# Another order, bank assignment and set of waits for the interleaved stages of an encoder tower

## The diff under test

- `SKEW` goes from 8 to 9: `gather` stays at tile offset 0 and every other stage of the first block moves one further, so that a gather is issued one tile earlier against its use; the gathers alternate between two semaphores.
- The order of stages in `body` is new on GpSimd, TensorE, ScalarE and VectorE; most stages sit elsewhere in the list, and the PSUM areas are laid over the banks anew, with the waits that this asks for.
- GpSimd's two normalisations of heads 8 to 11 are each cut into two instructions of two heads.
- `spr21`, the spread of 64 rows of keys into `kb2_hi`, reads PSUM in place of the SBUF copy.
- The late weights are loaded after the first x is made; the experts' weights (6 MB) after the store of tile 1's h, and the zero rows after that of tile 5.

```diff
 ROWS = ("bv", "bo", "b2", "gamma1", "beta1", "gamma2", "beta2")
 VB = 8
 KEEP = 20
-SKEW = 8
+SKEW = 9
...
         ps = ctx.enter_context(nc.psum_tensor("ps", [P, 8, 512], F32))
-        SA = [ps[:, 0, :], ps[:, 1, :], ps[:, 5, 0:2 * P], ps[:, 6, 0:2 * P]]
-        SA_AB = ps[:, 0:2:1, :]
+        SA = [ps[:, 1, :], ps[:, 2, :], ps[:, 5, 0:2 * P], ps[:, 6, 0:2 * P]]
+        SA_AB = ps[:, 1:3:1, :]
         SA_CD = ps[:, 5:7:1, 0:2 * P]
-        SB = [ps[:, 0, :], ps[:, 1, :], ps[:, 2, 0:2 * P], ps[:, 3, 0:2 * P]]
-        SB_AB = ps[:, 0:2:1, :]
-        SB_CD = ps[:, 2:4:1, 0:2 * P]
-        XT = ps[:, 3, 0:2 * P]
-        QA = ps[:, 6, 0:2 * P]
-        KB = ps[:, 5, 0:P + D]
-        PT0 = ps[:, 4, :]
-        PT1 = ps[:, 6, :]
-        PT2 = ps[:, 7, :]
-        OO = ps[:, 7, 0:2 * P]
-        YY = ps[:, 7, 0:D]
-        H1T = ps[:, 7, 0:2 * P]
-        FA = ps[:, 2, 0:3 * P]
-        FB = ps[:, 3, 0:3 * P]
-        ZZ = ps[:, 2, 0:D]
-        XNT = ps[:, 4, 0:2 * P]
-        QA2 = ps[:, 2, 0:2 * P]
-        KB2 = ps[:, 0, 0:P]
+        SB = [ps[:, 5, :], ps[:, 6, :], ps[:, 3, 0:2 * P], ps[:, 4, 0:2 * P]]
+        SB_AB = ps[:, 5:7:1, :]
+        SB_CD = ps[:, 3:5:1, 0:2 * P]
+        XT = ps[:, 0, 0:2 * P]
+        QA = ps[:, 1, 0:2 * P]
+        KB = ps[:, 0, 0:P + D]
+        PT0 = ps[:, 0, :]
+        PT1 = ps[:, 7, :]
+        PT2 = ps[:, 2, :]
+        OO = ps[:, 3, 0:2 * P]
+        YY = ps[:, 4, 0:D]
+        H1T = ps[:, 2, 0:2 * P]
+        FA = ps[:, 4, 0:3 * P]
+        FB = ps[:, 7, 0:3 * P]
+        ZZ = ps[:, 3, 0:D]
+        XNT = ps[:, 0, 0:2 * P]
+        QA2 = ps[:, 3, 0:2 * P]
+        KB2 = ps[:, 4, 0:P]
         TOK = ps[:, 3, 0:3 * P]
-        P2T0 = ps[:, 7, :]
-        P2T1 = ps[:, 4, :]
-        P2T2 = ps[:, 1, :]
-        AA = ps[:, 7, 0:NG * P]
-        UU = ps[:, 4, 0:D]
-        X2T = ps[:, 1, 0:2 * P]
-        LG = ps[:, 5, 0:E]
-        RANK = ps[:, 4, 0:E]
-        COUNT = ps[:, 4, E:2 * E]
+        P2T0 = ps[:, 1, :]
+        P2T1 = ps[:, 7, :]
+        P2T2 = ps[:, 3, :]
+        AA = ps[:, 1, 0:NG * P]
+        UU = ps[:, 7, 0:D]
+        X2T = ps[:, 7, 0:2 * P]
+        LG = ps[:, 2, 0:E]
+        RANK = ps[:, 2, 0:E]
+        COUNT = ps[:, 2, E:2 * E]
...
             for dst, src in CONSTS:
                 sp.dma_start(dst, src).then_inc(consts_in, 16)
+            sp.wait_ge(x_ready, 1)
             for dst, src in LATE:
                 sp.dma_start(dst, src).then_inc(late_in, 16)
-            sp.wait_ge(zeros_ready, 3)
-            sp.dma_start(regions[E * R:E * R + SPARE * P, :].rearrange("(s p) w -> p s w", p=P),
-                         zero_rows[:]).then_inc(spare_out, 16)
-            for n in range(U):
-                sp.dma_start(out[TOKENS + 2 * n * P:TOKENS + 2 * (n + 1) * P, :].rearrange("(s p) d -> p s d", p=P),
-                             zero_rows[:, 2 * n:2 * n + 2, 0:D]).then_inc(spare_out, 16)
-            sp.wait_ge(x_ready, 1)
-            sp.dma_start(m1_sb[:], m1).then_inc(moe_in, 16)
-            sp.dma_start(m2_sb[:], m2).then_inc(moe_in, 16)
+            def load_expert_weights():
+                sp.dma_start(m1_sb[:], m1).then_inc(moe_in, 16)
+                sp.dma_start(m2_sb[:], m2).then_inc(moe_in, 16)
+
+            def fill_spare_rows():
+                sp.wait_ge(zeros_ready, 3)
+                sp.dma_start(regions[E * R:E * R + SPARE * P, :].rearrange("(s p) w -> p s w", p=P),
+                             zero_rows[:]).then_inc(spare_out, 16)
+                for n in range(U):
+                    sp.dma_start(out[TOKENS + 2 * n * P:TOKENS + 2 * (n + 1) * P, :].rearrange("(s p) d -> p s d", p=P),
+                                 zero_rows[:, 2 * n:2 * n + 2, 0:D]).then_inc(spare_out, 16)
...
             for t in range(T):
                 store_h2(t)
+                if t == 1:
+                    load_expert_weights()
+                if t == 5:
+                    fill_spare_rows()
             sp.wait_ge(zeros_ready, 3)
             sp.wait_ge(filled_out, 1)
...
                 if t > 1:
                     pool.wait_ge(res_ready, t - 1)
                 pool.indirect_dma_start(xg[:, t % 2, :], None, emb, bass.IndirectOffsetOnAxis(ap=idx_sb[:, t:t + 1], axis=0)
-                                        ).then_inc(rows_in, 16)
+                                        ).then_inc(rows_in[t % 2], 16)
             def embed(t):
-                pool.wait_ge(rows_in, 16 * (t + 1))
+                pool.wait_ge(rows_in[t % 2], 16 * (t // 2 + 1))
                 if t > 0:
                     pool.wait_ge(xT_ps, t)
                 pool.tensor_tensor(x[:], xg[:, t % 2, :], pe_sb[:], ALU.add).then_inc(x_ready, 1)
...
                     pool.wait_ge(h2_out, 16 * (t - 15))
                 pool.tensor_tensor(hrow(t), xg[:, t % 2, :], pebo_sb[:], ALU.add).then_inc(res_ready, 1)
-            def norm2(t):
+            def norm2a(t):
                 pool.wait_ge(r2_ready, t + 1)
-                pool.tensor_tensor(prob[:, 8:12, :], prob[:, 8:12, :], rsum[:, 8:12, None].broadcast_to([P, 4, P]),
-                                   ALU.mult).then_inc(pn2_ready, 1)
+                pool.tensor_tensor(prob[:, 8:10, :], prob[:, 8:10, :], rsum[:, 8:10, None].broadcast_to([P, 2, P]),
+                                   ALU.mult).then_inc(pn2a_ready, 1)
+
+            def norm2b(t):
+                pool.wait_ge(pn2a_ready, t + 1)
+                pool.tensor_tensor(prob[:, 10:12, :], prob[:, 10:12, :], rsum[:, 10:12, None].broadcast_to([P, 2, P]),
+                                   ALU.mult).then_inc(pn2b_ready, 1)
...
-            def norq2(t):
+            def norq2a(t):
                 pool.wait_ge(rq2_ready, t + 1)
-                pool.tensor_tensor(prob2[:, 8:12, :], prob2[:, 8:12, :], rsum2[:, 8:12, None].broadcast_to([P, 4, P]),
-                                   ALU.mult).then_inc(qn2_ready, 1)
+                pool.tensor_tensor(prob2[:, 8:10, :], prob2[:, 8:10, :], rsum2[:, 8:10, None].broadcast_to([P, 2, P]),
+                                   ALU.mult).then_inc(qn2a_ready, 1)
+
+            def norq2b(t):
+                pool.wait_ge(qn2a_ready, t + 1)
+                pool.tensor_tensor(prob2[:, 10:12, :], prob2[:, 10:12, :], rsum2[:, 10:12, None].broadcast_to([P, 2, P]),
+                                   ALU.mult).then_inc(qn2b_ready, 1)
...
             pool.memset(zero_rows[:, :, D + 1:W], 1.0).then_inc(zeros_ready, 1)
             def body(i):
...
                 if i > 0:
                     at(i, 0, gather)
...
-                if i > 0:
-                    at(i, 0, embed)
...
+                at(i, 9, ids)
+                at(i, 9, sc1)
+                at(i, 6, norq2a)
+                at(i, 6, norq2b)
+                at(i, 7, eps3)
+                at(i, 5, eps2)
+                at(i, 7, pow3)
+                at(i, 5, pow2)
+                if i > 1:
+                    at(i, 1, embed)
+                at(i, 9, sc0)
+                at(i, 1, res)
+                at(i, 3, pow0)
+                at(i, 4, pow1)
+                at(i, 5, spr20)
+                at(i, 2, norm2a)
+                at(i, 2, norm2b)
+                at(i, 3, h1b)
             pool.wait_ge(zeros_ready, 3)
...
             def qkv_full(t):
                 pe_.wait_ge(xT_ready, t + 1)
                 if t > 0:
-                    pe_.wait_ge(pT1_ready, t)
-                if t > 5:
-                    pe_.wait_ge(lg_ready, t - 5)
+                    pe_.wait_ge(pT0_ready, t)
                 lo, hi = xT_sb[:, 0:P], xT_sb[:, P:2 * P]
                 pe_.matmul(QA[:, 0:P], wqkv_sb[:, 0:P], lo, start=True, stop=False, skip_group_check=True)
                 pe_.matmul(KB[:, 0:P], wqkv_sb[:, P:2 * P], hi, start=True, stop=False, skip_group_check=True)
...
                 return mm
             def s(t):
-                pe_.wait_ge(v_ready, t + 1)
+                pe_.wait_ge(kbd_hi_ready, t + 1)
                 if t > 3:
-                    pe_.wait_ge(p2T2_ready, t - 3)
+                    pe_.wait_ge(q1_ready, t - 3)
                 band_scores(SA, qT[:, 0, :], qT[:, 1, :], kbd_lo, kbd_hi).then_inc(s_ps, 1)
...
             def pT0(t):
+                pe_.wait_ge(xT_ready, min(t + 2, T))
                 transposed_heads(PT0, prob, 0).then_inc(pT0_ps, 1)
             def pT1(t):
-                pe_.wait_ge(p2_ready, t + 1)
                 pe_.wait_ge(pn01_ready, t + 1)
+                if t > 3:
+                    pe_.wait_ge(p2T1_ready, t - 3)
                 transposed_heads(PT1, prob, 1).then_inc(pT1_ps, 1)
             def pT2(t):
-                pe_.wait_ge(pn2_ready, t + 1)
+                pe_.wait_ge(pn2b_ready, t + 1)
                 if t > 0:
                     pe_.wait_ge(h1T_ready, t)
+                if t > 4:
+                    pe_.wait_ge(filled_ready, t - 4)
                 transposed_heads(PT2, prob, 2).then_inc(pT2_ps, 1)
             def o(t):
                 pe_.wait_ge(pT2_ready, t + 1)
```

(219 more changed lines are left out.)

95 lines of the change are left out of this document (2 added, 93 removed).

## The program it belongs to

```python
def tok(tokens):                     # first block
    x = emb[tokens] + pos_encoding
    q, k, v = heads(x @ wq + bq), heads(x @ wk + bk), heads(x @ wv + bv)
    w = softmax(q @ k.T / sqrt(16))
    h1 = layer_norm(x + (w @ v) @ wo + bo, gamma1, beta1)     # eps added to the deviation
    return layer_norm(h1 + relu(h1 @ w1 + b1) @ w2 + b2, gamma2, beta2)

def attn(x):                         # second block, x is the plain layer norm of h
    Q, K = x @ Wq.T, x @ Wk.T        # 12 heads of 16
    A = softmax(betas * (Q @ K.T))
    return A @ (K @ Wq) + A.T @ (Q @ Wk)      # per head, summed over heads

def ffn(x):                          # third block, x is the plain layer norm of h
    logits = x @ router_w.T
    p, idx = top_k(softmax(logits), 2)
    p = p / (1 + 0.1 * (softmax(logits).sum(0) - 1) + 0.01)[idx];  p = p / p.sum()
    return sum_k p_k * (silu(x @ w1[idx_k]) @ w2[idx_k])

h = tok(x);  h = h + attn(norm(h));  h = h + ffn(norm(h))
```

## Where the time went without the edit

| | before |
|---|---|
| median of the runs | 1705.52 us |
| profiled execution, its own time | 1704.15 us |
| its span | 1702.3 us |
| TensorE busy | 1605.3 us (94%) |
| VectorE busy | 1360.4 us (80%) |
| ScalarE busy | 1115.6 us (66%) |
| GpSimd busy | 951.7 us (56%) |
| busy from 100 to 700 us: TensorE, VectorE, ScalarE, GpSimd | 582.84, 549.11, 496.27, 338.38 us |
| busy from 1280 to 1702 us: TensorE, VectorE | 411.09, 245.75 us |
| start of VectorE's xn instruction in two successive tiles | 602.13 and 620.92 us |

### Its profile

One profiled execution on the slowest core, in us unless ns is written; L12 is line 12 of the kernel. 1 busy time (PEld: TensorE's weight loads), 2 busy tenths in 40 slices (PEclk: granted clock), 3 DMA queues, 4 the chain that ended last, 5 costly groups with the idle time before them and its releaser, 6 DMA issues.

```text
span 1702.3 us, 51507 instructions
## 1 busy us (share of the span) xinstructions
PE 1605.3 (94%) x17594; PEld 1444.9 (85%) x17594; DVE 1360.4 (80%) x4649; ACT 1115.6 (66%) x4627; POOL 951.7 (56%) x1313
## 2 busy tenths in 40 slices
PE   4899999999999999999999999999869999999997
PEld 3788888888888888888888888888759999999997
DVE  3689899999989998998899999989765666666664
ACT  3688888888888888887888888888623222222221
POOL 3345555555555555555555555555533666666666
PEclk8999999999999999999999999999979999999999
DMA  8000100000010001000100000000013444444443
GB/s 274 8 11 24 28 21 21 26 26 21 20 27 24 21 23 28 21 21 23 28 21 21 26 26 21 21 26 23 21 50 70 69 68 66 66 65 67 66 66 38
DMA packets 63816, 67.89 MB, mean 40 GB/s; under 512 B 9858, under 2 KB 59523, under 8 KB 63363
## 3 DMA queue, kind: packets, MB, share of 16 engines
q0 software_dynamic: 28800, 32.85, 11.9%
q1 hardware_dynamic: 34242, 32.05, 6.5%
q10 hardware_dynamic: 576, 0.41, 0.1%
HBM read 30.02 MB, written 35.27 MB: 38 GB/s over the span
## 4 chain that ended last, share of the span: by engine, by line
PE 66%; DVE 25%; DMA 4%; issue 2%; ACT 2%; POOL 1%; POOLq 0%; DVEq 0%
PE ps L901 9%; PE ps L728 7%; PE ps L881 6%; PE ps L711 5%; DVE prob L1154 5%; PE ps L654 4%; PE ps L667 4%; PE ps L690 4%; PE ps L888 4%; PE ps L797 3%; DVE kb_hi L1247 3%; PE ps L719 3%; DMA out<-prob,dest 3%; DVE h L1195 2%; DVE imp L1325 2%; PE ps L622 2%
## 5 line engine op out<-in xcount | busy, mean ns | idle before, releaser
L942 ACT ACTIVATE prob<-ps,nmax 128x128 f32<-128x128 f32 x1536 | 548.4, 397 | 42.2 <-DVE nmax L1143 42.2
L942 ACT ACTIVATION_READ_ACCUMULATOR prob<-ps,nmax 128x1 f32 x1536 | 362.6, 236 | 0.0
L604 POOL DMA_INDIRECT out<-prob,dest x136 | 227.8, 1675 | 46.1 <-issue 26.2
L667 PE MATMUL ps<-id_sb,prob 128*128 128x128 f32 x1536 | 229.1, 280 | 20.1 <-DVE prob L1154 13.4
L1143 DVE TENSOR_REDUCE nmax<-ps 128x8 f32<-128x1024 f32 (+1 forms) x256 | 240.9, 942 | 8.6 <-PE ps L654 8.6
L1070 ACT ACTIVATE prob<-ps 128x512 f32<-128x512 f32 x102 | 60.8, 596 | 276.4 <-PE ps L888 276.4
L667 PEld LDWEIGHTS ps<-id_sb,prob 128*128 128x128 f32 x1536 | 184.1, 146 | 37.0 <-ACT prob L942 17.9
L1154 DVE TENSOR_TENSOR prob<-prob,rsum 128x1024 f32<-128x1024 f32 x128 | 157.3, 1229 | 0.3
L933 ACT ACTIVATE probT<-ps 128x512 f32<-128x512 f32 x192 | 117.3, 612 | 57.5 <-PE ps L667 57.5
L728 PE MATMUL ps<-w_sb,hid 128*128 128x192 f32 x768 | 135.7, 327 | 0.5 <-ACT hid L982 0.5
L602 POOL TENSOR_TENSOR ptick_sb<-half_sb 128x1 f32<-128x1 f32 x136 | 67.5, 496 | 120.2 <-DVE prob L1503 93.8
(11 more groups left out here) (238 smaller groups left out, 4870.2 us busy)
## 6 DMA issues: line engine op xcount, KB each, us to landing
xr<-regions SPq DMA_DIRECT2D x136, 100.5 KB, 2.6
m_sb<-in_m SPq DMA_DIRECT2D x2, 3072.0 KB, 15.8
out<-h_ring SPq DMA_DIRECT2D x64, 96.0 KB, 1.6
out<-prob,dest POOLq DMA_INDIRECT x136, 3.9
regions<-xs,slot POOLq DMA_INDIRECT x128, 2.7
w_sb<-in_w SPq DMA_DIRECT2D x2, 576.0 KB
xg<-in_emb,idx_sb POOLq DMA_INDIRECT x64, 3.5
regions<-zero_rows SPq DMA_DIRECT2D x1, 804.0 KB, 5.6
```

The costliest lines, as they stand in the source:

```text
L604: pool.indirect_dma_start(out, bass.IndirectOffsetOnAxis(ap=dest[n][:, 0:1], axis=0), yo[:, n % 4, :], None, compute_op=ALU.add).then_inc( ...
L667: mm = pe_.transpose(dst[:, n * P:(n + 1) * P], src[:, 4 * part + n, :], id_sb[:])
L942: e = act.activation(dst[:, h, :], bank[:, n * P:(n + 1) * P], ACT.Exp, bias=nm[:, h:h + 1], accum_out=ls[:, h:h + 1])
```

## Expected

The prediction took TensorE and VectorE together to bound the steady stretch through a chain of waits. From 1705.5 us it took 19 and 6 us off and added 2, giving 1682 us, with a range of 1656 to 1716 us.

## On the chip

The edit saved 2.5% of the run time.

The changed kernel takes 1661.01 us (four runs, 1659.94 to 1662.24) against 1704.47 us before (four runs, 1703.37 to 1706.81): a ratio of 0.9747, 95% interval 0.9735 to 0.9758, 43 us less.

The account below looks back on a forecast made before the run.

Parts of the forecast that it names:

- What bounds the tile: In the steady tiles TensorE and VectorE bound together; TensorE waits at the transpose of h, 0.55 us a tile.
- The two operations as the carriers: On VectorE's path to h, kb_hi read from PSUM gives 0.39 us and halved GpSimd normalisations perhaps 0.4 us by imp.
- The size: In the steady tiles, 0.3 us of TensorE's 0.55 us wait is won, 19 us in 64 tiles.
- The start: In the first 100 us, gathers issued a tile ahead, with the expert weights out of their way, give 6 us.
- The expert weights near 100 us: Near 100 us the expert weights' loads meet gathers and scatters, charged at 2 us.
- The other side: New banks make TensorE wait on ScalarE's copies or exponentials, 0.55 us a tile more: 1736 us; chance of slower 0.20.

## Afterwards

### Why the prediction was right, and where it was not

The main cause of the 43 us is that TensorE no longer waits for h, VectorE's result at the end of its stretch of instructions from z (its sum after the second feed-forward product) to h (the first layer norm). It was forecast as the place of the gain. Before, TensorE's matmuls idled 23.1 us in 42 tiles there, 0.55 us a tile; after, TensorE is busy 600.00 of 600 us. 0.55 us in 63 tiles is 35 us of the 45 us that the tower lost between its first and its last z. The rest is a second cause that was not forecast: TensorE's own list is 0.2 us a tile shorter, as two stages of one array shape now stand side by side; 0.19 us in 63 tiles is 12 us. The two make 2 us more than the 45, as the first and last tiles are not steady.

The forecast was the sum of 19 us less in the tower, 6 us less at the start and 2 us more near 100 us: 1682 us, 21 us above the measured 1661. The tower gave 45 us, the start and the stretch near 100 us nothing, and the tower's end and the experts cost 3 us more. So the direction came out by the mechanism that was named, but the sum is as near as it is partly by luck, as the 6 us that did not come made up for some of the tower's.

- **What bounds the tile**: right. In the order of before, with the keys' spread kb_hi alone read from PSUM, the path from z to h became 0.34 us shorter and so did the tile, one for one (1688.88 us against 1704.72). With that and the halved normalisations TensorE's wait for h was gone and the kernel took 1675.73 us, 31 us less.
- **The two operations as the carriers**: this step failed for the changed kernel, though it holds in the order of before. The forecast had the spread read from PSUM give 0.39 us and the halved normalisations 0.4 us by imp, a sum of 8 elements. With both alone, from start to next start, the spread gave 0.45 us, imp 0.51 us and a product of 8 elements between them 0.28 us, a cast of two elements took 0.47 us back, and the path fell by 0.77 us. But with both put back in the new order the kernel takes 1663.05 us, 0.9743 of before against 0.9747 with them, no difference clear of the intervals. The new order shortens the path from 6.65 to about 5.0 us without them: imp runs before GpSimd's normalisation (0.22 us in place of 1.09) and the spread, from SBUF, takes 0.55 us in place of 0.88, so TensorE has what it needs either way. The Trainium skill ("SBUF — State Buffer", section "Who interferes with whom") says that a VectorE instruction with two SBUF inputs contends with a GpSimd one that reads SBUF, and that one with at most one SBUF input, outside the modes in which VectorE uses two ports, does not. For the spread the traces agree: 0.88 us from SBUF beside GpSimd's spread of the other keys (kb_lo), and 0.43 us with one input in PSUM, still beside it. The cast has one SBUF input and yet took 0.48 us beside a GpSimd instruction, against 0.13; which mode it ran in no run shows.
- **The size**: this is the term that was mis-sized. The forecast took 0.3 of the 0.55 us, 19 us in 64 tiles, and held the 0.55 us to be about all that an order can win while TensorE is busy 18.2 us a tile. All 0.55 us went, and 0.2 us more: 18.2 us was not a floor. The 0.2 us is the difference between two kernels in which TensorE does not wait for h: the two operations in the old order, 18.22 us a tile, and the changed kernel, 18.03 us. By the starts of the products it stands in one place. In the old order the last 64-row product of q, k and v (stage qkv_rest) is followed by 32-column products (stage o) after 0.25 us; in the new one the 64-row products of ff1_rest follow it after 0.05 us. The list has nine changes of array shape a tile in place of ten. A small product of another shape forced in between, which makes two more changes, cost 23 us in all, 0.31 us a tile. The Trainium skill ("TensorEngine Tiling (Array Packing)", section "Key Properties") has it that changing the tiling mode drains TensorE; the 0.25 us against 0.05 us bear out that a change costs time.
- **The start**: the forecast of 6 us was wrong. GpSimd's x waited 6.5 us for gathered rows in place of 24.0, and TensorE 10.0 us in one wait for x in place of 14.8 in three, but the first z starts at 52.7 us in both. In the chain of work the first products of q, k and v start 1.35 us earlier (11.93 in place of 13.28 us), but those of the second tile at 27.63 in place of 27.68 us: in the changed kernel they wait for ScalarE's copy of the transposed probabilities (0.61 us), whose bank they use now. From there the first tiles run product, maximum and exponential in turn in both kernels, and no gather stands in the chain.
- **The expert weights near 100 us**: the charge of 2 us was not needed. From 100 to 140 us, while they load, TensorE is busy 40.00 of 40 us, and the tiles there take 18.0 to 18.1 us as later. What did cost is the end of the tower, 2.4 us between the last z and the experts, which was not forecast and was not taken apart.
- **The other side**, new waits of TensorE on ScalarE: they did not come in the changed kernel, but they lie one place away. With ff1_rest moved behind o in TensorE's list the kernel took 1714.73 us, some 52 us more, of which 13 us is the change of shape and the rest comes through a ScalarE copy that stands behind another instruction in its list.

Not settled: which of the many moves on VectorE, GpSimd and in the banks is needed to shorten the path; only the two operations were separated from the rest. GpSimd's wait for gathered rows in the steady tiles (55.0 us in 43 tiles before) is gone in the changed kernel too. No run tests the earlier gather alone, but the two operations in the old order ended TensorE's wait for h with 52.8 us of that wait still there.

### What to carry to other kernels

Find the path between two engines whose wait recurs in every tile, and count what it would be without the instructions that another engine stretches; here either those instructions or their place in the lists would do, and doing both gained once. When the bounding engine is never idle, its own list still holds time: stages with the same array shape belong side by side, if no other engine's list has to wait for what is pushed back. A gather that comes sooner was worth nothing here, where the first tiles are a chain of other work.

### What the runs showed of the hardware

- A VectorE instruction of 8 elements with two SBUF inputs (imp) took 1.01 to 1.09 us when it started beside a GpSimd instruction of 1.04 us that reads SBUF, and 0.58 us beside one of 0.61 us: each time the two ended within 0.02 us of each other. In the changed kernel, where GpSimd runs an instruction of one column beside it, it took 0.22 us. A cast of two elements took 0.48 us beside a GpSimd instruction of 0.59 us on 192 columns, and 0.13 us beside one of one column.
- TensorE's next stage starts 0.25 us behind a 64-row product of 192 columns where it is of 32-column products, and 0.05 us behind it where it is of 64-row ones. A 128-row product of 8 columns put between two 64-row stages costs 0.31 us a tile, of which 0.03 us is its own.
- Loading the 6 MB of expert weights in the busy stretch (163 and 185 GB/s from 100 to 120 and 120 to 140 us) did not slow a TensorE-bound tile: those between 102 and 156 us took 18.02, 18.09 and 18.06 us, against 18.04 us later.
